# Relative-score shift by DMA: one run a row and all copies from one queue, raw bodies ahead of scores, weights two steps earlier

**Profile.** The page is one execution under the profiler, slowest core; times in us unless marked ns, Lnnn a source line. Parts: engine busy times, 40 slices in busy tenths (PEclk is TensorE's granted clock), DMA queues, the critical chain, the costliest instruction groups (busy, mean ns, idle before and its releaser), DMA issues. The chain is left out here.

```text
span 122.0 us, 3774 instructions; the slowest of 8 cores (115.4 to 122.0 us)
## 1 busy us (share of the span) xinstructions
PE 99.0 (81%) x1464; PEld 57.8 (47%) x1465; DVE 61.5 (50%) x220; ACT 56.5 (46%) x132; POOL 47.6 (39%) x80
## 2 busy tenths in 40 slices
PE   6939999999869697996997987869399979987051
PEld 2415353464436464533865527635184647562040
DVE  0068772954353345625414253191603375789963
ACT  4003455454776555374395375441221645642720
POOL 8227690499964133404404040342401342112740
PEclk9999999999999999999999999995557999999965
DMA  1999134353345334435546355563330000000001
GB/s 28 232 282 286 60 95 140 95 169 93 109 142 146 93 107 130 122 98 144 165 125 207 84 190 132 148 217 95 104 108 0 5 0 0 0 0 5 0 0 43
DMA packets 10148, 12.82 MB, mean 105 GB/s; under 512 B 2321, under 2 KB 5009, under 8 KB 10130
## 3 DMA queue, kind: packets, MB, share of 16 engines
q1 hardware_dynamic: 8306, 10.03, 29.1%
q10 hardware_dynamic: 1824, 2.54, 7.3%
HBM read 4.04 MB, written 0.13 MB: 34 GB/s over the span
## 5 line engine op out<-in xcount | busy, mean ns | idle before, releaser
L426 POOL TENSOR_SCALAR s_sb<-s_sb,s_max 128x512 f32<-128x512 f32 x32 | 21.9, 694 | 45.2 <-DVE s_max L787 45.2
L787 DVE CUSTOM_DVE_ANT_0 s_sb<-ps,bd 128x512 f32<-128x512 f32 x32 | 20.8, 689 | 18.0 <-PE ps L1126 8.8
L540 ACT ACTIVATE prob<-ps 128x512 f32<-128x512 f32 x32 | 17.5, 596 | 14.7 <-PE ps L1146 12.2
L520 ACT ACTIVATE raw_sb<-ps 128x512 f32<-128x512 f32 x32 | 17.5, 604 | 6.6 <-PE ps L1091 6.6
L1126 PE MATMUL ps<-keys,qu 32*32 32x512 f32 x256 | 18.3, 628 | 2.6 <-DVE s_max L787 2.5
L1146 PE MATMUL ps<-wa,s_sb 128*128 128x128 f32 x128 | 18.2, 286 | 1.9 <-DVE raw_sb L739 1.3
L1091 PE MATMUL ps<-rp,qv 32*32 32x512 f32 x256 | 17.4, 598 | 0.0
L1146 PEld LDWEIGHTS ps<-wa,s_sb 128*128 128x128 f32 x128 | 14.8, 146 | 5.4 <-issue 2.1
L739 DVE COPY raw_sb<-ps 128x16 f32<-128x16 f32 x16 | 2.8, 175 | 25.6 <-PE ps L1100 25.6
L1100 PEld LDWEIGHTS ps<-rp,qv 32*32 32x32 f32 x256 | 4.8, 103 | 12.8 <-ACT prob L540 7.6
L1160 PE MATMUL ps<-prob,v_ext 128*32 128x128 f32 x256 | 9.3, 293 | 1.5 <-DVE o_nat L813 1.5
(11 more groups left out here) (143 smaller groups left out, 143.3 us busy)
## 6 DMA issues: line engine op xcount, KB each, us to landing
bd<-raw_sb SPq DMA_DIRECT2D x96, 64.0 KB, 2.0
bd<-raw_sb ACTq DMA_DIRECT2D x32, 64.0 KB, 2.2
wb<-pack_b SPq DMA_DIRECT2D x4, 263.5 KB, 3.7
x<-x_all SPq DMA_DIRECT2D x4, 256.0 KB, 8.0
wi<-w_int SPq DMA_DIRECT2D x1, 576.0 KB, 8.5
wave<-waves ACTq DMA_DIRECT2D x1, 288.0 KB, 5.8
wa<-pack_a SPq DMA_DIRECT2D x1, 276.0 KB, 7.0
wb<-pack_b SPq DMA_DIRECT2D x1, 262.0 KB, 3.1
```

Source lines behind the costliest of these rows:

```text
L426: pool.tensor_scalar(s_sb[:, u % S_RING, :], s_sb[:, u % S_RING, :], -1.0, s_max[:, u % (2 * S_RING):u % (2 * S_RING) + 1], ALU.mult, ALU. ...
L520: act.activation(raw_room(u)[:, 0:L], B(RAW[u % 2]), ACT.Copy).then_inc(S["raw_out"], 1)
L540: act.activation(to.rearrange("p h c (s n) -> p h c s n", s=4), B(TURN[u % 2]).rearrange("p (c s h n) -> p h c s n", c=CHUNKS, s=4, h=PAIR ...
L787: dve.tensor_tensor_reduce(s_sb[:, u % S_RING, :], B(SCORE[u % 2]), bd_room(u), -1.0, BIG, ALU.add, ALU.min, s_max[:, u % (2 * S_RING):u % ...
```

**Starting point.**

| | before |
|---|---|
| median of 2 runs | 124.98 us (124.3 to 125.67) |
| profiled execution, its own time | 123.92 us |
| its span, slowest core (core 0) | 122.0 us |
| spans of the 8 cores | 115.4 to 122.0 us |
| TensorE busy | 99.0 us (81%) |
| VectorE busy | 61.5 us (50%) |
| ScalarE busy | 56.5 us (46%) |
| GpSimd busy | 47.6 us (39%) |
| shift copies | 96 by SyncE's queue, 32 by ScalarE's, 64.0 KB each |

**Reference program.**

```python
def _rel_shift(x):
    B, H, Lq, Lr = x.shape
    xp = jnp.concatenate([jnp.zeros((B, H, Lq, 1), x.dtype), x], axis=-1)
    xp = xp.reshape(B, H, Lr + 1, Lq)
    return xp[:, :, 1:].reshape(B, H, Lq, Lr)[..., Lr - Lq:]
...
rp = (r @ Wr.T).reshape(2 * Lq - 1, H, d_head).transpose(1, 0, 2)
AC = jnp.einsum('bhid,bhjd->bhij', q + u_bias[None, :, None, :], k)
BD = jnp.einsum('bhid,hjd->bhij', q + v_bias[None, :, None, :], rp)
BD = _rel_shift(BD)
attn = jax.nn.softmax((AC + BD) * scale, axis=-1)
out = jnp.einsum('bhij,bhjd->bhid', attn, v)
```

**Change tried.** Each room of `bd` becomes 520 columns wide, as those of `raw_sb` are. A shift copy then moves one run of 1,032 columns (520 + 512) a row for both blocks of the pair, where it moved two runs of 512. The sums still read columns 0 to 511 of each room. All 8 copies of a pair are issued by SyncE. On TensorE the bodies of the pair 3 ahead go before the step's scores, and the ends stay behind them. The weights are loaded at steps 3 to 7.

```diff
+RUN = RAW_W + L
...
-BY_SP = 6
...
-        bd = sb("bd", [P, BD_RING, L])
+        bd = sb("bd", [P, BD_RING, RAW_W])
...
         def bd_room(u):
-            return bd[:, u % BD_RING, :]
+            return bd[:, u % BD_RING, 0:L]
...
         def shift_rows(queue, k, r):
 
-            at, to = 2 * k % RAW_RING, 2 * k % BD_RING
-            queue.dma_start(bd[r::SPAN, to:to + 2, :], raw_sb[r::SPAN, at:at + 2, SPAN - 1 - r:SPAN - 1 - r + L])\
-                .then_inc(window_in[k % RINGS], 16)
+            at, to, skip = 2 * k % RAW_RING, 2 * k % BD_RING, SPAN - 1 - r
+            source, target = (a[r::SPAN, i:i + 2, :].rearrange("p u n -> p (u n)") for a, i in ((raw_sb, at), (bd, to)))
+            queue.dma_start(target[:, 0:RUN], source[:, skip:skip + RUN]).then_inc(window_in[k % RINGS], 16)
...
-                for r in range(BY_SP):
+                for r in range(SPAN):
                     shift_rows(sp, k, r)
...
             def raw_pair_out(k):
                 raw_out(2 * k)
                 raw_out(2 * k + 1)
-
-                act.wait_ge(S["raw_out"], 2 * (k + 1))
-                act.wait_ge(S["ends_out"], k + 1)
-                if 2 * k >= BD_RING:
-                    act.wait_ge(S["summed"], 2 * k - BD_RING + 2)
-                for r in range(BY_SP, SPAN):
-                    shift_rows(act, k, r)
...
-            def raws(k):
-
+            def raw_bodies(k):
                 raw_body(2 * k, "raw_even")
                 raw_body(2 * k + 1, "raw_odd")
+
+            def raw_ends(k):
                 if k >= AHEAD + 2:
                     pe.wait_ge(S["exped"], 2 * (k - AHEAD - 1))
                 raw_end(2 * k, "end_even")
...
             def scores_and_raws(k):
 
+                if k + AHEAD < PHASES:
+                    raw_ready(k + AHEAD)
+                    raw_bodies(k + AHEAD)
                 scores_ready(k)
                 score(2 * k, "score_even")
                 score(2 * k + 1, "score_odd")
                 if k + AHEAD < PHASES:
-                    raw_ready(k + AHEAD)
                     if k == 1:
                         pe.wait_ge(S["qu_out"], PAIR * 2)
-                    raws(k + AHEAD)
+                    raw_ends(k + AHEAD)
...
-STEP_WEIGHTS = 5
+STEP_WEIGHTS = 3
```

More of the change, by code:

```diff
@@ L1225, in raw_phase @@
                 raw_ready(k)
-                raws(k)
+                raw_bodies(k)
+                raw_ends(k)
             raw_phase(0)
```

**Estimate beforehand.** SyncE's nearly full queue was taken as the bound: 128 copies at 0.49 us take 68 us, as now. About a quarter of 13.1 us of waits, 3.5 us, was the gain, giving 121.5 us, between 117.5 and 130.

**After the run.** The kernel now needs 12.5% more time.

The changed kernel takes 140.3 us (median of 12 runs, 138.39 to 141.29) beside 124.18 us for the kernel before (10 runs, 123.03 to 125.69). The ratio is 1.125, with a 95% interval of 1.115 to 1.135: slower by one eighth. Medians here are of all runs, ratios and intervals of the fast ones alone, those in which no die was slowed, so that the two can differ a little.

The account below looks back on a forecast made before the run.

Parts of the forecast that it names:

- What bounds the loop: Block-pair loop, about 15 to 90 us: SyncE's queue of shift copies is nearly full, 96 copies some 68 us.
- The price of a copy: SyncE's queue in the loop: a shift copy with one run a row was estimated at 0.49 us, against 593 ns.
- The sum with that price: SyncE's queue in the loop: at 0.49 us each, 128 copies take 68 us, as 96 did before.
- the rival case: SyncE's queue: a copy still holds it 0.59 us, 13 us more, half hidden, time 131 us; slower had chance 0.28.
- A quarter of 13.1 us: Loop waits, 8.0 us of VectorE's sums plus 5.1 us of TensorE: about a quarter, 3.5 us, was to be gained.
- Taking ScalarE's two issues a pair, 19 us in all, is a gain: ScalarE, between raw evacuation and exponentials: removing two issues a pair, 1.2 us, some 19 us in all, helps the gain.
- Bodies ahead of scores give part of 3.5 us: TensorE in the loop: bodies fill its waits for sums, sharing the 3.5 us gain with ScalarE's relief.
- Half of 13 us is hidden: SyncE's queue in the loop, slower case: of 13 us more issuing half is hidden, giving 131 us.

**Why the prediction was wrong.**

The main cause of the 16.1 us that the changed kernel is slower (140.3 us for 124.18 us) is the place of issue: all 8 shift copies of a pair stand in SyncE's queue, 128 in place of 96, and each takes it 0.68 us from start to start on average (589 ns of issue in the median, a gap of 0.04 us, and some issues of 1.2 to 2.0 us). With 8 by SyncE put alone into the kernel before, it took 139.5 us; with 2 of 8 given back to ScalarE in the changed kernel, and all else left as changed, it took 121.98 us, where the kernel before takes 122.91 us on the same chip. With 1 of 8 given back it took 129.84 us. A lower clock is not the cause: with 8 by SyncE one core at 0.912 of full clock took 133.7 us, and in the kernel before one at 0.915 took 119.3 us.

Point by point:

- **What bounds the loop: right.** SyncE's queue was said to be nearly full and all was said to hang on the price of a copy. The queue was busy through 75.2 us of the loop before, and through 91.9 us of it after.
- **The price of a copy: wrong, and this is the step that failed.** It was put at 0.49 us, so that 128 copies would take 68 us as 96 did. The estimate lay among prices of other transfers with one run a row: 343 ns for stores at the very end, 487 ns for the biases of one partition, 582 ns and more for weight loads in the loop. Measured were 589 ns in the median and 87.3 us for 128, 19 us more than the 68.1 us of before. Only the weight loads moved many partitions in that queue between copies; they have 8 rows of data for each row of a copy and cost nearly the same, 0.58 to 0.59 us. A copy with one run a row does take 0.49 to 0.52 us where it is the first of its pair, but the seven behind it took 589 ns each in the median, and those are what the loop pays for.
- **The sum with that price: not like for like.** The 68 us of before were measured and hold some long issues; the 68 us of after (128 times 0.49 and a gap of 0.04) leave them out. 96 times 0.593 and 0.04 is 61 us, so long issues made some 7 us, and with them the forecast price gives at least about 75 us and not 68: by this estimate SyncE's queue would have held some 7 us more even at that price. The 13 us more of the rival case, 81 less 68, has the same fault; like for like it is some 20 us, and 19.2 us were measured. (A quarter of 13.1 us is also 3.3 us and not 3.5, which changes nothing.)
- **Taking ScalarE's two issues a pair, 19 us in all, is a gain: its wait went, the time did not.** The wait of TensorE for exponentials, ahead of the ends, went from 3.8 to 8.1 us (over the cores) to 0.2 to 1.3 us, but the sums then waited 9.8 to 21.5 us for copies instead of 0.9 to 8.0. With 3 of the 8 copies issued by ScalarE the same wait of TensorE was 16.2 us and the time 124.95 us, a ratio of 1.020 (1.011 to 1.029) to the kernel before. So ScalarE's issues do cost; of the splits that were run, 6 and 2 has the lowest time.
- **Bodies ahead of scores give part of 3.5 us: not seen.** Alone, the order gave a ratio of 0.995 (0.987 to 1.0035), and TensorE's wait for exponentials stayed at 5.1 us (core 0). That TensorE's pauses end when copies land, whatever stands ahead of the scores, would explain it, but no run shows it.
- **Half of 13 us is hidden, in the rival case of 131 us: wrong in size.** The right side was named, with the right mechanism: a copy still holds the queue for 0.59 us. But 96 copies already filled 75.2 us of the loop nearly without a pause, so little more could be hidden: of 19.2 us more issuing, 16.8 us lengthened the stretch, and the time grew by 16.1 us.

On what the 0.59 us is: the Trainium skill, page "Perfetto Trace Analysis", section "DMA Instruction — HWDGE (DVE, Sync)", says that the profiler's window of such an instruction runs from its semaphores being met to the end of descriptor generation and of the sequencer's own semaphore steps, and holds no data movement. The trace agrees: with half the bytes the window stayed at 589 ns, while the landing fell from 2.0 to 1.8 us. The Trainium skill, page "DMA: Bandwidth & Descriptors", section "Issuing engines are not separate DMA queues", says that starting DMAs from several engines only saves issue time on the sequencer, "which is usually small relative to the DMA itself". Here the measurement weighs it otherwise: one copy's 0.68 us is a third of its 2.0 us to landing, and landings overlap while issues in one queue don't, so 128 of them took 87.3 us of a 137.5 us span.

What stays open: which part of an issue fixes the 589 ns, why the first copy of a pair, the biases (487 ns) and the last stores (343 to 354 ns) took less, and what the issues of 1.2 to 2.0 us wait for. Early weights were not run alone; with them, the order and the long run together, and the issues split 6 to 2, the kernel took 121.98 us beside 122.91 us, within the spread of single runs.

**What to carry to other kernels.**

Count the DMA issues of each queue in a loop and multiply by the pitch seen in that very loop, here 0.68 to 0.73 us, before moving issues from one queue to another; between 32 KB and 64.5 KB a copy, and between one run and two, it hardly changed. Take the price from transfers that stand behind others in that queue and move as many partitions, not from single small ones or from the end of the kernel. Compare sums made the same way, long issues in both or in neither. If two issuing engines are both near their limit, moving an issue only moves its cost; fewer issues are the thing to try next, which no run here did.

**What the runs showed of the hardware.**

- A copy with one run a row had a lowest issue time of 486 ns, and one with two runs 547 ns, yet the medians were 589 and 593 ns. The saving of 61 ns is in the first copy of each pair and not in those behind it. Even there the queue gained little, as the gap ahead of the first was 0.1 us and ahead of the others 0.04 us.
- A load of 128 rows (263.5 KB, 581 ns in the median), a copy of 16 rows (64.5 KB, 589 ns) and one of 16 rows with half the bytes (589 ns) hold the queue about equally long.
- SyncE's price didn't depend on ScalarE's share: its median was 589 to 590 ns with 0, 1, 2 or 3 of the 8 copies issued by ScalarE. ScalarE's did not stay the same: its first copy of a pair took 493 to 497 ns in the median, but the one behind it 640 ns with 2 a pair, and those behind it 736 ns with 3 a pair (slowest core of each run). Whether the two queues share something that only ScalarE pays for isn't shown.
